# Rows sorted by expert into fixed regions, with places found in the block loop, and VectorE's sum ahead of the product in both edge passes

### What does this kernel compute?

```python
H = layernorm(x)
msg(idx, W, b) = concat([H[idx], E, H[idx] + E, H[idx] * E]) @ W.T + b      # 4 * 256 -> 256
agg = segment_sum(concat([msg(src, W_fwd, b_fwd), msg(dst, W_back, b_back)]), concat([dst, src]))
x1  = x + layernorm(leaky_relu(agg / max(cnt, 1)) + H) * gamma + beta
xn  = layernorm(x1)
e   = argmax(xn @ router_w.T + router_b)                                    # 32 experts
out = x1 + relu(relu(xn @ W1[e] + b1[e]) @ W2[e] + b2[e])                   # 256 -> 64 -> 256
```

### What was edited?

Four things:

- The table of rows by expert gets a fixed region of 3328 rows per expert and a spare tile. The fill of the table in the first pass is gone; instead 128 empty rows are written behind the last row of each expert, 32 transfers on three queues, once the counts are known. Tiles of the last stage are loaded one by one from computed rows.
- A row's place is found in the block loop: two small matmuls and four small VectorE operations per block, in a turn that is one block deeper. GpSimd scatters each block's rows inside the loop, and its code there is unrolled. The computation of places and tables behind the loop is replaced by a shorter one.
- In both edge passes VectorE adds a tile's sums before it forms a product, which is now three tiles ahead and not two.
- Sixteen matmuls that nothing reads, instead of six, run before the last stage.

```diff
+REG = (N // P + 2) * P
+SPARE = NX * REG
...
-        xs_dram = dram("rows_by_expert", (FT * P, XR))
+        xs_dram = dram("rows_by_expert", (SPARE + P, XR))
...
+        def pad_ends(eng, kind, e0, e1, signal):
+            for e in range(e0, e1, 4):
+                _, ends = nc.values_load_multi_w_load_instructions(
+                    ends_x[0:1, e:e + 4], engines=[kind], min_val=0, max_val=SPARE - P,
+                    skip_runtime_bounds_check_because="a region's base and a count of at most N")
+                for row in ends:
+                    eng.dma_start(xs_dram[bass.ds(row, P), :].rearrange("(p a) w -> p (a w)", a=4),
+                                  pad_rows).then_inc(signal, 16)
...
-            sp.wait_ge(xs_out, 16 * NBLK)
+            sp.wait_ge(pad_ready, 2)
+            sp.dma_start(xs_dram[SPARE:SPARE + P, :].rearrange("(p a) w -> p (a w)", a=4),
+                         pad_rows).then_inc(pads_out, 16)
+            sp.wait_ge(ends_known, 1)
+            pad_ends(sp, mybir.EngineType.SP, 0, 12, pads_out)
+            sp.wait_ge(xs_out, 16 * (NBLK + NX - 24))
+            sp.wait_ge(pads_out, 16 * (24 + 1))
+            sp.wait_ge(tiles_known, 1)
             def load_rows(k):
+                _, row = nc.values_load_multi_w_load_instructions(
+                    tile_row[0:1, k * ES:(k + 1) * ES], engines=[mybir.EngineType.SP], min_val=0, max_val=SPARE,
+                    skip_runtime_bounds_check_because="clamped to the spare rows when computed")
                 if k >= XB:
                     for t in range((k - XB) * ES, (k - XB + 1) * ES):
                         sp.wait_ge(out_done[t % YG], 16 * (t // YG + 1))
-                sp.dma_start(xt2[k % XB], xs_dram[k * ES * P:(k + 1) * ES * P, :].rearrange("(s p) d -> p s d", p=P)
-                             ).then_inc(xt_in[k % XB], 16)
+                for s in range(ES):
+                    sp.dma_start(xt2[k % XB][:, s, :], xs_dram[bass.ds(row[s], P), :]).then_inc(xt_in[k % XB], 16)
...
-            g.memset(pad_row[:, 0:XR - 1], 0.0).then_inc(pad_ready, 1)
-            g.memset(pad_row[:, XR - 1:XR].bitcast(I32), 1 << 20).then_inc(pad_ready, 1)
...
-            with g.Fori(1, NBLK + 1) as b1_:
-                b = b1_ - 1
-                xb = arena[:, bass.ds(b * SW + 2 * D, D)]
-                g.wait_ge(hx_in, 32 * b1_)
-                g.tensor_tensor(xb, xb, be_r, ALU.add).then_inc(xb_ready, 1)
-            g.wait_ge(block_done, NBLK)
-            g.iota(node_id, pattern=[[P, NBLK]], base=0, channel_multiplier=1).then_inc(ids_ready, 1)
-            g.wait_ge(ids_ready, 1)
-            g.wait_ge(xs_init, 16)
-            g.wait_ge(slots_x_ready, 1)
-            for b in range(NBLK):
-                n = P if b < NBLK - 1 else TAIL
-                g.indirect_dma_start(
-                    out=xs_dram[:, :], out_offset=bass.IndirectOffsetOnAxis(ap=slot_xi[0:n, b:b + 1], axis=0),
-                    in_=S0[0:n, b, 0:XR], in_offset=None).then_inc(xs_out, 16)
+            for i in range(NBLK + 8):
+                if i < NBLK:
+                    xb = arena[:, i * SW + 2 * D:i * SW + 3 * D]
+                    g.wait_ge(hx_in, 32 * (i + 1))
+                    g.tensor_tensor(xb, xb, be_r, ALU.add).then_inc(xb_ready, 1)
+                if i == NBLK + 1:
+                    g.wait_ge(agg_ready, NBLK)
+                    g.memset(pad_rows, 0.0).then_inc(pad_ready, 1)
+                    g.wait_ge(pad_ready, 1)
+                    g.memset(pad_rows.bitcast(I32).rearrange("p (a w) -> p a w", a=4)[:, :, XR - 1], 1 << 20
+                             ).then_inc(pad_ready, 1)
+                if i >= 8:
+                    b = i - 8
+                    n = P if b < NBLK - 1 else TAIL
+                    g.wait_ge(block_done, b + 1)
+                    g.iota(node_id[:, b, :], pattern=[[1, 1]], base=b * P, channel_multiplier=1).then_inc(ids_ready, 1)
+                    g.wait_ge(ids_ready, b + 1)
+                    g.wait_ge(place_known, b + 1)
+                    g.indirect_dma_start(
+                        out=xs_dram[:, :], out_offset=bass.IndirectOffsetOnAxis(ap=slot_xi[0:n, b:b + 1], axis=0),
+                        in_=S0[0:n, b, 0:XR], in_offset=None).then_inc(xs_out, 16)
+            g.wait_ge(ends_known, 1)
+            pad_ends(g, mybir.EngineType.Pool, 24, NX, xs_out)
...
-            a.dma_start(xs_dram.rearrange("(p g) w -> p g w", p=P),
-                        pad_row.rearrange("p (g w) -> p g w", g=1).broadcast_to([P, FT, XR])
-                        ).then_inc(xs_init, 16)
...
+            a.wait_ge(pad_ready, 2)
+            a.wait_ge(ends_known, 1)
+            pad_ends(a, mybir.EngineType.Activation, 12, 24, pads_out)
...
-            AHEAD = 2
+            AHEAD = 3
...
                 for u in range(UNROLL):
-                    if not last or u + AHEAD < UNROLL:
-                        product(d, k, u + AHEAD)
                     sums = arena[:, bass.ds(blocks[u] * SW + d * FROM_AT, SW)]
                     n = k * UNROLL + u
                     v.wait_ge(mm_done, n + UNROLL + 1)
                     v.wait_ge(summed, n + RING)
                     v.tensor_tensor(sums, sums, ps[u % RING][:, 0:SW], ALU.add).then_inc(summed, 1)
+                    if not last or u + AHEAD < UNROLL:
+                        product(d, k, u + AHEAD)
...
+            done(v.tensor_scalar(chosen_sum, iota_f[:, 0:NX], float(REG), ident[:, 0:1], ALU.mult, ALU.mult))
...
+                if has(i, 7):
+                    b = i - 7
+                    b1_ = b + 1 if isinstance(b, int) else v.snap(b + 1)
+                    v.wait_ge(place_ready, b1_)
+                    v.scalar_tensor_tensor(spoiled, place_ps, 1.0, chosen, ALU.mult, ALU.mult,
+                                           accum_out=slot_x).then_inc(place_sum, 1)
+                    v.tensor_tensor(chosen_sum, chosen_sum, chosen, ALU.add).then_inc(sum_ready, 1)
+                    v.wait_ge(place_sum, b1_)
+                    v.tensor_copy(col(slot_xi, b), slot_x).then_inc(place_known, 1)
...
-                    v.tensor_copy(col(eid, b), mi8[:, 0:1]).then_inc(picked, 1)
+                    v.tensor_copy(eid, mi8[:, 0:1]).then_inc(picked, 1)
+                    v.wait_ge(const_ready, CONSTS)
+                    v.wait_ge(picked, b1_ + 1)
+                    if isinstance(b, int) and b == NBLK - 1:
+                        v.tensor_scalar(chosen, iota_f[:, 0:NX], eid, valid, ALU.is_equal, ALU.mult).then_inc(chosen_ready, 1)
+                    else:
+                        v.tensor_scalar(chosen, iota_f[:, 0:NX], eid, None, ALU.is_equal).then_inc(chosen_ready, 1)
...
-            Mv = M.rearrange("p (e b) -> p e b", e=NX)
-            ib = iota_f[:, 0:NX].rearrange("p (e a) -> p e a", a=1).broadcast_to([P, NX, NBLK])
-            eb = eid.rearrange("p (a b) -> p a b", a=1).broadcast_to([P, NX, NBLK])
-            done(v.tensor_tensor(Mv, ib, eb, ALU.is_equal))
...
+            v.wait_ge(sum_ready, NBLK)
+            v.wait_ge(place_known, NBLK)
+            v.nop().then_inc(chosen_ready, 1)
+            ex_c, ex_i, ex_t, ex_e, ex_s = ex[0], ex[1].bitcast(I32), ex[2], ex[3], ex[4]
+            v.wait_ge(place_ready, NBLK + 1)
+            v.tensor_copy(ends_x, sum_ps[0:1, :]).then_inc(ends_known, 1)
+            done(v.tensor_tensor(at_least, ident[0:FT, 0:NX], iota_f[0:FT, 0:NX], ALU.mult))
+            done(v.tensor_tensor(moved, ident[0:FT, NX:2 * NX], iota_f[0:FT, NX:2 * NX], ALU.mult))
+            done(v.tensor_tensor(moved, moved, at_least, ALU.add))
...
+            done(v.tensor_scalar(at_least, ex_e[0:FT, :], tile_no[0:FT, :], None, ALU.is_le))
+            done(v.tensor_tensor(moved, at_least, ex_s[0:FT, :], ALU.mult))
+            done(v.tensor_reduce(cols[:, 2:3], moved, AX.X, ALU.add))
+            done(v.tensor_reduce(cols[:, 0:1], at_least[:, 0:NX - 1], AX.X, ALU.add))
+            done(v.scalar_tensor_tensor(cols[:, 2:3], tile_no[0:FT, :], float(P), cols[:, 2:3], ALU.mult, ALU.add))
+            done(v.tensor_scalar(cols[:, 2:3], cols[:, 2:3], float(SPARE), None, ALU.min))
+            done(v.tensor_copy(cols_i[:, 0:1], cols[:, 0:1]))
+            done(v.tensor_scalar(cols_i[:, 1:2], cols_i[:, 0:1], 1, None, ALU.bitwise_and))
+            done(v.tensor_scalar(cols[:, 1:2], cols[:, 0:1], SW / 2, float(W_AT), ALU.mult, ALU.add))
+            v.scalar_tensor_tensor(cols[:, 1:2], cols_i[:, 1:2], W_LEN - SW / 2, cols[:, 1:2],
+                                   ALU.mult, ALU.add).then_inc(chosen_ready, 1)
+            v.wait_ge(place_ready, NBLK + 2)
+            tp = tile_ei.rearrange("p (t f) -> p t f", f=2)
+            done(v.tensor_copy(tile_row, col_ps[2]))
+            done(v.tensor_copy(tp[:, :, 0], col_ps[1]))
+            done(v.tensor_copy(tp[:, :, 1], col_ps[0]))
...
+                if has(i, 7):
+                    pe.wait_ge(chosen_ready, i - 6)
```

(84 more changed lines are left out.)

### Where does the old version spend its time?

The page is one execution under the profiler, slowest core; times in us unless marked ns, Lnnn a source line. Parts: engine busy times, 40 slices in busy tenths (PEclk is TensorE's granted clock), DMA queues, the critical chain, the costliest instruction groups (busy, mean ns, idle before and its releaser), DMA issues.

```text
span 2151.3 us, 39294 instructions
## 1 busy us (share of the span) xinstructions
PE 1635.7 (76%) x5309; PEld 972.2 (45%) x5309; DVE 1491.9 (69%) x3299; ACT 1203.3 (56%) x3458; POOL 1383.2 (64%) x1447
## 2 busy tenths in 40 slices
PE   5567657666666766657666899999999998998267
PEld 2233323333233333323333455555555556897167
DVE  7456546565565655656556899999999995776456
ACT  5657646565656656656565755555555554554034
POOL 3477757777777777777777577777777771000356
PEclk6699978888988888988888999999999999999589
DMA  6655595555555555555555576777777773114143
GB/s 204 210 155 153 157 233 163 157 148 155 155 152 156 150 154 157 151 157 151 153 153 153 165 204 201 204 203 201 204 202 205 204 195 73 40 50 84 42 133 86
DMA packets 294861, 337.43 MB, mean 157 GB/s; under 512 B 112888, under 2 KB 249228, under 8 KB 294187
## 3 DMA queue, kind: packets, MB, share of 16 engines
q0 software_dynamic: 66288, 176.71, 27.1%
q1 hardware_dynamic: 220322, 147.59, 26.2%
q10 hardware_dynamic: 8214, 12.72, 2.1%
HBM read 257.06 MB, written 84.04 MB: 159 GB/s over the span
## 4 chain that ended last, share of the span: by engine, by line
PE 38%; issue 22%; POOL 21%; DMA 9%; DVE 3%; ACT 3%; SPq 2%; POOLq 1%; DVEq 0%; ACTq 0%
PE ps L1263 18%; POOL X L493 11%; PE ps L1265 9%; POOL rows_by_src L502 8%; PE ps L1295 5%; DMA rows_by_src<-X,slot_to 4%; DMA X<-to_table 3%; PE ps L1357 1%; PE ps L1288 1%; DMA X<-h_rows,X 1%; PE ps L1368 1%; POOL rows_by_expert L552 1%; PE ps L1376 1%; ACT X L575 1%; ACT dist L610 0%
## 5 line engine op out<-in xcount | busy, mean ns | idle before, releaser
L1263 PE MATMUL ps<-X,PROH 128*128 128x512 f32 x1760 | 1009.3, 657 | 398.5 <-DMA X<-h_rows,X 377.2
L493 POOL DMA_INDIRECT X<-h_rows,X x880 | 844.7, 960 | 344.8 <-issue 216.6
L971 DVE TENSOR_TENSOR arena<-arena,ps 128x769 f32 x880 | 835.5, 949 | 5.9 <-PE ps L1265 3.8
L956 DVE TENSOR_TENSOR PROH<-X 128x256 f32<-128x256 f32 x880 | 377.4, 429 | 402.3 <-DMA X<-h_rows,X 273.8
L613 ACT ACTIVATE PROH<-dist,ones_m 128x128 f32<-128x128 f32 x880 | 353.4, 402 | 530.6 <-PE ps L1265 496.6
L1263 PEld LDWEIGHTS ps<-X,PROH 128*128 128x128 f32 x1760 | 346.1, 208 | 525.6 <-DMA X<-h_rows,X 261.4
L1265 PEld LDWEIGHTS ps<-PROH 128*128 128x128 f32 x1760 | 357.5, 204 | 492.3 <-issue 370.7
L1265 PE MATMUL ps<-PROH 128*128 128x257 f32 x1760 | 563.0, 403 | 9.0 <-DVE PROH L956 9.0
L502 POOL DMA_INDIRECT rows_by_src<-X,slot_to x416 | 422.2, 1015 | 129.4 <-issue 122.1
L610 ACT ACTIVATE dist<-iota_f,key_blk 128x128 f32<-128x128 f32 x440 | 176.7, 402 | 14.3
L610 ACT ACTIVATE dist<-iota_f,X 128x128 f32<-128x128 f32 x440 | 170.7, 388 | 2.5 <-DMA X<-rows_by_src 2.5
(11 more groups left out here) (218 smaller groups left out, 947.3 us busy)
## 6 DMA issues: line engine op xcount, KB each, us to landing
X<-rows_by_src SPq DMA_DIRECT2D x440, 129.0 KB
X<-in_edge_attr_dram SPq DMA_DIRECT2D x440, 128.0 KB
X<-h_rows,X POOLq DMA_INDIRECT x880, 3.0
rows_by_expert<-rows ACTq DMA_DIRECT2D x1, 7252.0 KB, 51.2
arena<-rows_by_expert SPq DMA_DIRECT2D x14, 518.0 KB, 3.9
X<-to_table SPq DMA_DIRECT2D x440, 3.0 KB
rows_by_src<-X,slot_to POOLq DMA_INDIRECT x416, 2.7
rows_by_src<-w_gnn SPq DMA_DIRECT2D x1, 3225.0 KB, 25.8
```

The source lines that it names most:

```text
L493: g.indirect_dma_start(out=Xv[:, u, at_:at_ + D], out_offset=None, in_=table_rows[:, :], in_offset=bass.IndirectOffsetOnAxis(ap=Xi[:, u, 2 ...
L956: v.tensor_tensor(PRv[:, u % RING, 0:D], Xv[:, u, 0:D], Xv[:, u, D:2 * D], ALU.mult).then_inc(prod_ready, 1)
L971: v.tensor_tensor(sums, sums, ps[u % RING][:, 0:SW], ALU.add).then_inc(summed, 1)
L1263: nc.tensor.matmul(acc[:, 0:512], OHv[:, u % RING, :], Xv[:, u, 0:2 * D], start=True, stop=True)
```

### How long did it take before?

| | |
|---|---|
| time | 2147.33 us |
| profiled execution | 2153.05 us, span 2151.3 us, granted clock 0.89 |
| busy | PE 1635.7 us, DVE 1491.9 us, ACT 1203.3 us, POOL 1383.2 us |
| L493, GpSimd's gathers | 880, 960 ns each |
| L502, GpSimd's sends | 416, 1015 ns each |
| L971, VectorE's sums | 880, 949 ns each |
| L956, VectorE's products | 880, 429 ns each |
| fill of `rows_by_expert`, one transfer | 7252 KB, 51.2 us from issue to landing |

### What did the forecast say?

GpSimd bounds the first pass, TensorE the second, VectorE and TensorE nearly alike the block loop. Passes -2, loop +18, extra turn +1.5, end -27, expert stage unchanged: about -10 us, 2137 us, range 2120 to 2156.

### What happened to the run time?

New time over old: 0.989, so faster.

The changed kernel takes 2125.62 us (median of 4 runs, 2123.2 to 2126.74), the kernel before 2147.19 us beside it; the ratio is 0.989, 95% interval 0.9873 to 0.9907, so 1.1% faster. The two medians are 21.6 us apart. The forecast was 10 us faster, 2137 us. One execution of a later run, 2559.8 us at a granted clock of 0.631, was in the slow state and is left out of that run's ratio.

The account below looks back on a forecast made before the run.

Parts of the forecast that it names:

- the fill: Both edge passes: removing the table's fill was included in 2 us of gain, together with VectorE's new order.
- The order in the passes: Both edge passes: VectorE's new order is of no use behind a full TensorE; within the 2 us of gain.
- The block loop: Block loop: four more small VectorE operations, three chained, cost about 0.75 us per block; some 24 turns make +18 us.
- the extra turn: End of the block loop: one more turn costs 1.5 us.
- The end: Loop's end to first expert tile: 34 us in place of 61.3, so -27 us, with 24 us for the empty rows.

Follow-up runs that it names:

- near copy: The changed kernel with VectorE's old order in both passes (product two tiles ahead, before the sum): 2124.93 us, ratio 0.9845 to the kernel before.

### Why was the prediction right or wrong?

**Main cause.** The larger part of the gain is the removed fill, a bulk write of 7252 KB that ran in the first pass. With a transfer of its size put back at its place the changed kernel took 2145.8 us, against 2124.9 for a near copy without it on the same chip: 20.9 us, where the kernel before took 2157.4. In the two profiles the passes are 15.2 us shorter, all of it gained while the fill ran. The rest comes from moving the search for the rows' places into the block loop. The end behind the loop got 31.3 us shorter by it and the loop 19.5 us longer, which leaves 12. More than half of the gain at the end comes from scatters that run before the loop ends: put behind the loop's additions and made to wait until all places are known, all else as changed, they made the kernel take 2146.2 us against 2127.4 beside it, 18.8 us more. With the expert stage's +0.7 us the terms give the 26.3 us between the two profiled executions; the medians are 21.6 us apart, and the profile of the kernel before is of a slower execution than its median.

**The step that failed: the fill.** The prediction gave the two edge passes 2 us of gain, "the removed fill of the table included". Its reasons concern the order of VectorE's code alone; for the fill it gave none, so this term was put at nothing without a reason. The passes gained 15.2 us, and this is most of the missing 12 us. The prediction had read rightly that the first pass follows GpSimd's row of gathers and sends, 1.28 us apart. It did not ask what GpSimd needs to go on: the row numbers of the next tile, which are loaded only when a send has landed and its buffer is free. During the fill the transfers' share was 0.88 in place of 0.53, one send took 10.9 us and the load behind it 9.4, where both together take 4 to 5 us otherwise, and GpSimd stood idle for such loads for 15.5 us. In the 80 us of the fill it was busy for 48.9 us, against 61.4 in the 80 us behind them. That stood in the trace of the kernel before: (61.4 - 48.9) / 61.4 of 80 us is 16 us. A look at the whole pass in one stretch averages it away.

The Trainium skill ("DMA: Bandwidth & Descriptors", Queues, rings and completion order) says that each DMA engine takes turns between the queues it has work for, a packet at a time. By that rule a long transfer on another queue delays the gathers without stopping them, and the traces agree: with the fill put back the gathers landed after 8.7 us, against 3.1 in the changed kernel.

**The block loop: the mechanism was right, the closeness of the number luck.** The forecast put the loop's loss at 18 us for 24 turns with four more small operations on VectorE and 1.5 us for the extra turn, and the profile has 19.5. That VectorE and TensorE are both at their end there was read from the profile before, and the runs bear it out: the turn of 7.22 us grew to 7.56 with TensorE's two products alone, to 7.74 with VectorE's four operations alone, to 7.83 with both. The two terms were both mis-sized. A turn grew by 0.61 us and not by 0.75, and the first four did not grow, so that from the first block to the last the loop lost 12.2 us. Of the rest, 6.3 us were lost behind the last block's first step, where the forecast had 1.5: the last routers follow each other every 3.2 to 3.4 us in place of 2.2 to 2.3, with the place steps between them. A second profile of the same kernel has the loop 14.9 us longer, and not 19.5.

**The end was nearly right.** The forecast was 34 us from the loop's end to the first expert tile, and it is 30.0, in a second profile 30.2. The 4.2 MB of empty rows took 24 us from the first issue to the last landing, 26 us in the forecast: 201 GB/s for most of that time, against the 202 of the forecast's sum, which had a margin on top. The reason was the right one as well, since the forecast named the big table on VectorE and the 25 scatters in a row as what falls away.

**The order in the passes.** The forecast of no gain for the new order of VectorE's sums and products held. With the old order put back the kernel took 2124.9 us, against 2125.6 and 2127.4 in two sets of runs of the changed one. Behind a TensorE that is busy 547.9 of 550 us in the second pass, and behind GpSimd's row in the first, it is worth nothing.

### What carries over to other kernels?

When a change removes a bulk transfer, price it in the stretch in which it ran, not over its stage. Compare the busy time of the engine that leads the stage inside the transfer's window with the same length beside it, and look for what that engine waits for by name in the window. A mean share of the DMA engines, 0.53 in the pass or 0.18 in the loop, does not tell whether a reader waits; the same fill cost 21 us in one and 23 us in the other. And a row of scatters is cheap when its indices come one by one beside other work, and stands on the path when the indices come all at once at the end: moving the scatters behind the loop's additions cost 4 us, and making them wait for the last place as well 19 us in all. A total that agrees with the forecast is no proof of its terms, as the block loop shows; compare term by term, and with a second profile.

### What did the runs show of the hardware?

The block loop of the changed kernel has turns of up to 8.3 us beside those of 7.83. In these, an operation of VectorE with two inputs in SBUF meets GpSimd's addition. Timeline of the changed kernel, two turns in a row:

```profile
1846.82 0.49 DVE L1119 SCALAR_TENSOR_TENSOR arena<-X,small,arena 128x256 f32 x1 [0.35 <-DVE X L1116]
1847.26 0.72 POOL L569 TENSOR_TENSOR arena<-arena,X 128x256 f32<-128x256 f32 x1 [5.58 <-DMA arena<-in_x_dram]
...
1854.66 0.96 DVE L1119 SCALAR_TENSOR_TENSOR arena<-X,small,arena 128x256 f32 x1 [0.35 <-DVE X L1116]
1854.71 0.63 POOL L569 TENSOR_TENSOR arena<-arena,X 128x256 f32<-128x256 f32 x1 [5.37 <-DMA arena<-in_x_dram]
```

Started 0.05 us apart, VectorE's takes 0.96 us in place of 0.49, and GpSimd's 0.63, no longer than it takes undisturbed (0.64 to 0.73 in the kernel before). A few turns later GpSimd's starts 0.08 us behind VectorE's, and it is the one that gets longer:

```profile
1903.51 0.49 DVE L1119 SCALAR_TENSOR_TENSOR arena<-X,small,arena 128x256 f32 x1 [0.35 <-DVE X L1116]
1903.59 0.99 POOL L569 TENSOR_TENSOR arena<-arena,X 128x256 f32<-128x256 f32 x1 [6.35 <-DMA arena<-in_x_dram]
```

The Trainium skill ("SBUF — State Buffer", SBUF: two separate sides) names a pair of ports that such an operation and one of GpSimd that reads SBUF take for the whole of an instruction; whichever starts first has it, and the other is blocked. The trace agrees that one of the two is blocked and the other is not. By the recorded starts the first is not always the winner: with VectorE's ahead by 0.05 us it was VectorE's that got longer.

In six turns of this trace VectorE's operation takes 0.58 to 0.96 us, 1.8 us more in all than at 0.49, and these turns are 1.9 us longer together than at 7.83. The second profile of the changed kernel has two such turns. So the collision explains the longer turns, and at under 2 us it is a small part of the loop's loss.
